# Attention in a vision tower: new orders of the same work on four engines

**Profile.** The page is one execution under the profiler, slowest core; times in us unless marked ns, Lnnn a source line. Parts: engine busy times, 40 slices in busy tenths (PEclk is TensorE's granted clock), DMA queues, the critical chain, the costliest instruction groups (busy, mean ns, idle before and its releaser), DMA issues. The chain is left out here.

```text
span 2005.6 us, 41743 instructions
## 1 busy us (share of the span) xinstructions
PE 1836.5 (92%) x12324; PEld 1276.9 (64%) x12324; DVE 1412.6 (70%) x4191; ACT 749.2 (37%) x1800; POOL 1014.8 (51%) x709
## 2 busy tenths in 40 slices
PE   5778879999999999999999999999729999999997
PEld 2344446666666666666666666666518888888886
DVE  6888825777777777687786787777736767665654
ACT  4666623333333323323333333333214434444443
POOL 0000037677776777777777777677522222344343
PEclk8776679999999999999999999999959999999999
DMA  8999740000000100000000001000046555576662
GB/s 345 384 364 362 290 131 17 27 30 27 27 29 27 35 21 30 32 27 27 29 26 27 29 26 32 24 29 25 19 129 206 180 197 168 184 250 218 205 220 72
DMA packets 135263, 226.91 MB, mean 113 GB/s; under 512 B 35454, under 2 KB 103815, under 8 KB 135022
## 3 DMA queue, kind: packets, MB, share of 16 engines
q1 hardware_dynamic: 118862, 203.90, 29.8%
q0 software_dynamic: 14928, 20.88, 3.1%
q10 hardware_dynamic: 1360, 1.00, 0.2%
HBM read 180.53 MB, written 37.28 MB: 109 GB/s over the span
## 5 line engine op out<-in xcount | busy, mean ns | idle before, releaser
L955 POOL TENSOR_TENSOR att_swapped<-att_swapped,att_sin_t 128x784 f32<-128x784 f32 x192 | 355.6, 1852 | 416.5 <-ACT att_swapped L865 415.7
L963 POOL TENSOR_TENSOR att_rot<-att_rot,att_swapped 128x784 f32<-128x784 f32 x192 | 355.7, 1853 | 96.4 <-DVE att_rot L1041 91.0
L668 PE MATMUL pj<-att_x,att_wqk 128*128 128x392 f32 x768 | 298.8, 512 | 10.0 <-DMA att_sin_t<-in_c_sin 10.0
L865 ACT ACTIVATE att_swapped<-pj 128x784 f32<-128x784 f32 x192 | 158.0, 823 | 373.3 <-PE pj L676 295.6
L1722 POOL DMA_INDIRECT out<-ffn_y,ffn_token x112 | 115.0, 1027 | 280.3 <-DVE ffn_y L1468 255.1
L738 PEld LDWEIGHTS s_bank<-att_rot 64*128 64x128 f32 (+1 forms) x3072 | 211.4, 162 | 60.2 <-issue 11.2
L1051 DVE TENSOR_TENSOR att_sm<-s_bank,att_mask 128x528 f32<-128x528 f32 x192 | 135.7, 707 | 155.8 <-PE s_bank L738 113.1
L1693 ACT ACTIVATE ffn_hid<-ffn_h,ffn_b 128x256 f32<-128x256 f32 x336 | 134.9, 474 | 281.2 <-PE ffn_h L1605 279.8
L1618 PE MATMUL ffn_o<-ffn_w,ffn_hid 128*128 128x192 f32 x1344 | 229.2, 327 | 0.0
L1618 PEld LDWEIGHTS ffn_o<-ffn_w,ffn_hid 128*128 128x128 f32 x1344 | 217.0, 190 | 0.6 <-issue 0.3
L738 PE MATMUL s_bank<-att_rot 64*128 64x196 f32 (+1 forms) x3072 | 211.1, 276 | 5.5 <-POOL att_rot L963 5.5
(11 more groups left out here) (167 smaller groups left out, 2751.9 us busy)
## 6 DMA issues: line engine op xcount, KB each, us to landing
tok_patches<-in_patches SPq DMA_DIRECT2D x98, 768.0 KB, 6.3
ffn_w<-in_w SPq DMA_DIRECT2D x112, 576.0 KB
att_x<-xT SPq DMA_DIRECT2D x32, 392.0 KB, 2.8
ffn_rows<-dispatched SPq DMA_DIRECT2D x56, 196.0 KB, 2.8
h_rows<-tok_hs SPq DMA_DIRECT2D x98, 96.5 KB, 5.6
att_hres<-h_rows SPq DMA_DIRECT2D x32, 193.0 KB
ffn_b<-in_b SPq DMA_DIRECT2D x56, 96.0 KB
ffn_fix_rows<-dispatched SPq DMA_DIRECT2D x24, 196.0 KB
```

What stands on the lines that cost most here:

```text
L668: ins = pe.matmul(out(side), lhs(side, slice(0, 128), 1 - side, side), rhs(side, slice(0, 128), 1 - side, side), start=first, stop=not first)
L865: act.activation(swapped[:, n % 2].rearrange("p t i n -> p t (i n)"), pj[QK_SLOT[n]][:, ::-1, 0:2 * N], ACT.Copy).then_inc(qk_swapped, 1)
L955: pool.tensor_tensor(swapped[:, n % 2], swapped[:, n % 2], sin_t[:, n % 2].unsqueeze(2).broadcast_to([128, 2, 2, N]), ALU.mult).then_inc(q ...
L963: pool.tensor_tensor(dst, dst, swapped[:, n % 2], ALU.add).then_inc(qk_rotated, 1)
```

**Starting point.**

| | before |
|---|---|
| median of 3 runs | 2009.73 us |
| the profiled execution | 2007.67 us, span 2005.6 us |
| busy TensorE / VectorE / GpSimd / ScalarE, whole span | 92% / 70% / 51% / 37% |
| first and last start of a query or key projection on TensorE | 264.1 and 1431.0 us |
| TensorE busy in 600 to 800, 800 to 1000, 1000 to 1200 us | 192.50, 194.44, 191.73 us of 200 each |
| VectorE busy in the same | 151.97, 148.56, 153.54 us |
| GpSimd busy in the same | 143.04, 145.28, 144.81 us |
| granted TensorE clock in the same | 1.00 (full speed) |

**Reference program.**

```python
def _L0_attn_ref(x, Wq, Wk, Wv, Wg, Wo, gn_weight, gn_bias):      # x (64, 196, 192), after a layernorm
    H, DQK, DV = 6, 128, 64
    Q = _xpos((x @ Wq).reshape(B, T, H, DQK), 1.0)                # rotary with decay
    K = _xpos((x @ Wk).reshape(B, T, H, DQK), -1.0)
    V = (x @ Wv).reshape(B, T, H, DV)
    scores = jnp.einsum('bihd,bjhd->bhij', Q, K) * DQK ** (-0.5)
    scores = scores * _decay_mask(T)[None]                        # causal, no softmax
    concat = jnp.einsum('bhij,bjhv->bihv', scores, V).reshape(B, T, H * DV)
    g = concat.transpose(0, 2, 1).reshape(B, H, DV, T)
    g = (g - mean) / jnp.sqrt(var + 1e-05)                        # over (DV, T); then weight and bias, and back: normed
    return normed * jax.nn.silu(x @ Wg) @ Wo
```

**Change tried.** Only the order of calls in the `pair` functions of four engines is changed, the PSUM buffer of units 4 and 5 and of the two value products, and the waits that follow from both. Each operation and its shape stay as they were.

```diff
@@ -562,7 +562,7 @@
         s_bank = ctx.enter_context(nc.psum_tensor("s_bank", [128, 2, 512], F32))
         o_bank = ctx.enter_context(nc.psum_tensor("o_bank", [128, 512], F32))
         m_bank = ctx.enter_context(nc.psum_tensor("m_bank", [128, 512], F32))
-        QK_SLOT, G_SLOT = (0, 1, 0, 1, 1, 0), (0, 1)
+        QK_SLOT, V_SLOT, G_SLOT = (0, 1, 0, 1, 0, 1), (1, 0), (0, 1)
 
         qk_weights_in, weights_in = sem("qk_weights_in"), sem("weights_in")
         ones_made = sem("ones_made")
@@ -686,16 +686,18 @@
                 bank = pj[QK_SLOT[n]]
                 if n == 0:
                     if later(p):
-                        pe.wait_ge(qk_straight, p * 6)
+                        pe.wait_ge(g_gated, p * 2 - 1)
                 elif n == 1:
                     if later(p):
                         pe.wait_ge(g_gated, p * 2)
-                elif n < 4:
-                    pe.wait_ge(qk_straight, p * 6 + (n - 1))
+                elif n == 2:
+                    pe.wait_ge(qk_straight, p * 6 + 1)
+                elif n == 3:
+                    pe.wait_ge(qk_straight, p * 6 + 2)
                 elif n == 4:
-                    pe.wait_ge(v_copied, p * 2 + 2)
-                else:
-                    pe.wait_ge(g_gated, p * 2 + 1)
+                    pe.wait_ge(qk_straight, p * 6 + 3)
+                elif n == 5:
+                    pe.wait_ge(v_copied, p * 2 + 1)
                 product(lambda side: bank[:, side, 0:2 * N],
                         lambda side, at, c, k: wqk[at, n, k],
                         lambda side, at, c, k: x[at, par, c].rearrange("p i n -> p (i n)"),
@@ -703,8 +705,11 @@
 
             def values(p, par, i, wide_first):
 
-                bank = pj[i]
-                pe.wait_ge(qk_straight, p * 6 + (3 + i))
+                bank = pj[V_SLOT[i]]
+                if i == 0:
+                    pe.wait_ge(qk_straight, p * 6 + 4)
+                else:
+                    pe.wait_ge(qk_straight, p * 6 + 5)
                 product(lambda side: bank[0:CHUNKS[side].stop - CHUNKS[side].start, side, 0:H * DV + E],
                         lambda side, at, c, k: x[at, par, c, i, CHUNKS[side]],
                         lambda side, at, c, k: wv[at, k],
@@ -714,9 +719,9 @@
 
                 bank = pj[G_SLOT[part]]
                 if part == 0:
-                    pe.wait_ge(v_copied, p * 2 + 1)
+                    pe.wait_ge(v_copied, p * 2 + 2)
                 else:
-                    pe.wait_ge(qk_straight, p * 6 + 5)
+                    pe.wait_ge(qk_straight, p * 6 + 6)
 
                 def moving(side, at, c, k):
                     return x[at, par, c].rearrange("p i n -> p (i n)") if part == 0 else x[at, par, c, side]
@@ -743,8 +748,10 @@
                 pe.wait_ge(s_decayed, p * 6 + (2 * hp + 2))
                 if hp:
                     pe.wait_ge(o_copied, p * 3 + hp)
-                elif later(p):
-                    pe.wait_ge(stats_read, p)
+                else:
+                    pe.wait_ge(v_copied, p * 2 + 2)
+                    if later(p):
+                        pe.wait_ge(stats_read, p)
                 for i in range(2):
                     for t, keys in enumerate(CHUNKS):
                         for j in range(2):
@@ -803,44 +810,45 @@
             def pair(r, par):
                 p = r * 2 + par
                 now, gated, added, routed = live(p), live(p - 1), live(p - 2), live(p - 3)
-                if now:
-                    pe.wait_ge(x_in[par], r * 16 + 16)
-                    project(p, par, 0, True)
                 if gated:
                     scores(p - 1, 1 - par, 2, 0)
                 if now:
-                    project(p, par, 1, False)
+                    pe.wait_ge(x_in[par], r * 16 + 16)
+                    project(p, par, 0, False)
                 if added:
                     project_out(p - 2, par, 0)
+                if now:
+                    project(p, par, 1, True)
                 if gated:
                     scores(p - 1, 1 - par, 2, 1)
                 if now:
                     project(p, par, 2, False)
+                if added:
+                    project_out(p - 2, par, 1)
+                if now:
+                    project(p, par, 3, True)
+                    scores(p, par, 0, 0)
                 if gated:
                     outputs(p - 1, 2)
-                if added:
-                    project_out(p - 2, par, 1)
-                if now:
-                    project(p, par, 3, True)
-                    scores(p, par, 0, 0)
+                if now:
+                    project(p, par, 4, False)
                     if not later(p):
                         pe.wait_ge(weights_in, ALL_IN)
                         fold_switch()
-                    values(p, par, 0, False)
+                    values(p, par, 0, True)
+                    scores(p, par, 0, 1)
+                    values(p, par, 1, False)
+                if gated:
+                    group_statistics(p - 1)
                 if routed:
                     prefix(p - 3)
-                if gated:
-                    group_statistics(p - 1)
-                if now:
-                    values(p, par, 1, True)
-                    scores(p, par, 0, 1)
-                    gates(p, par, 0, False)
-                    project(p, par, 4, True)
+                if now:
+                    project(p, par, 5, True)
                     scores(p, par, 1, 0)
                     outputs(p, 0)
-                    project(p, par, 5, True)
+                    gates(p, par, 0, True)
                     scores(p, par, 1, 1)
-                    gates(p, par, 1, True)
+                    gates(p, par, 1, False)
                     outputs(p, 1)
 
             pe.wait_ge(ones_made, 1)
@@ -884,7 +892,7 @@
 
                     act.wait_ge(o_made, p * 3)
                     act.wait_ge(z_scaled, p)
-                act.activation(v[:, i], pj[i][:, :, 0:H * DV + E], ACT.Copy).then_inc(v_copied, 1)
+                act.activation(v[:, i], pj[V_SLOT[i]][:, :, 0:H * DV + E], ACT.Copy).then_inc(v_copied, 1)
 
             def half_tanh(p, par, part):
 
@@ -910,30 +918,29 @@
             def pair(r, par):
                 p = r * 2 + par
                 now, gated, added, routed = live(p), live(p - 1), live(p - 2), live(p - 3)
+                if routed:
+                    exponentiate(p - 3, 1 - par)
                 if now:
                     swap(p, 0)
                     swap(p, 1)
+                    swap(p, 2)
+                    swap(p, 3)
+                    swap(p, 4)
                 if gated:
                     copy_outputs(p - 1, 1 - par, 2)
                 if now:
-                    swap(p, 2)
-                if routed:
-                    exponentiate(p - 3, 1 - par)
-                if now:
-                    swap(p, 3)
                     copy_values(p, 0)
                     copy_values(p, 1)
-                    half_tanh(p, par, 0)
-                    swap(p, 4)
                     swap(p, 5)
                     copy_outputs(p, par, 0)
                 if gated:
                     normalize_outputs(p - 1, 1 - par, 0)
                 if now:
-                    half_tanh(p, par, 1)
+                    half_tanh(p, par, 0)
                 if gated:
                     normalize_outputs(p - 1, 1 - par, 1)
                 if now:
+                    half_tanh(p, par, 1)
                     copy_outputs(p, par, 1)
 
             for r in range(2):
@@ -985,20 +992,19 @@
                 if gated:
                     scale_logits(r - 1 + par, p - 1, 1 - par)
                 if now:
+                    rotate(p, par, 0)
                     turn(p, 1)
-                    rotate(p, par, 0)
                     rotate(p, par, 1)
                     turn(p, 2)
                     rotate(p, par, 2)
                     turn(p, 3)
                     rotate(p, par, 3)
+                    turn(p, 4)
+                    turn(p, 5)
+                    rotate(p, par, 4)
+                    rotate(p, par, 5)
                 if routed:
                     dispatch(p - 3, 1 - par)
-                if now:
-                    turn(p, 4)
-                    rotate(p, par, 4)
-                    turn(p, 5)
-                    rotate(p, par, 5)
 
             pool.wait_ge(qk_weights_in, QK_IN)
             for r in range(2):
@@ -1186,72 +1192,71 @@
             def pair(r, par):
                 p = r * 2 + par
                 now, gated, added, routed = live(p), live(p - 1), live(p - 2), live(p - 3)
+                if routed:
+                    shift_logits(p - 3, 1 - par)
                 if gated:
                     decay(p - 1, 2, 0)
                 if routed:
-                    shift_logits(p - 3, 1 - par)
+                    choose_experts(p - 3)
                 if now:
                     straighten(p, par, 0)
+                if routed:
```

(103 more changed lines are left out.)

**Predicted.** TensorE was taken to set the pace in the attention, with only its waits changing: new idle of 1.1 to 1.4 us a pair against 1.12 gave 0 to 9 us longer, likeliest 3, so 2013 us, range 1999 to 2032.

**Effect.** The edit cost 3.3% of the run time.

| | before | after |
|---|---|---|
| median | 2010.49 us (4 runs) | 2076.86 us (4 runs, 2076.02 to 2078.63) |
| ratio | | 1.0331, 95% interval 1.0313 to 1.0349 |
| span of the profiled execution | 2005.6 us | 2073.3 us |
| TensorE busy, 600 to 1200 us | 578.67 us | 554.05 us |
| VectorE busy, 600 to 1200 us | 454.07 us | 401.63 us |

The change costs 66 us, about 2 us for each of the 32 pairs. (The last two rows are sums of three windows of 200 us.) VectorE is busy for less of the time than before, and yet TensorE waits for it more.

The account below looks back on a forecast made before the run.

Parts of the forecast that it names:

- the work of TensorE: Attention matmuls: same products per pair and 14 turns between 64-row and 128-row products, so only TensorE's waits can change.
- its new wait: TensorE's second value product waits for unit 4's straightening, behind head-pair 0's second scores: 1.08 us idle in every pair.
- the balance with the waits that go: TensorE: 1.1 to 1.4 us new idle a pair against 1.12 in two vanishing straightening waits; 0 to 9 us longer.
- the other places looked safe by 0.6 us or more: TensorE's waits outside the value products and unit 2: margins of 0.6 us or more, two places named.
- the gated outputs before the first output projection: First named safe place: gated outputs needed ahead of the first output projection, with 0.6 us or more to spare.
- the last rotation before the next pair's scores: Second named safe place, where dispatch now precedes the first turn: 0.6 us or more to spare.
- the way to faster: VectorE's small operations shorten where GpSimd rests; value product idles about 0.9 us; 0.2 us a pair less, about 2003 us.

**Why the prediction was wrong.**

**The main cause of the loss.** The new orders put GpSimd's last two rotations beside the three small products with which VectorE makes the scales of the group normalization. Two of these are held until a rotation ends: 1.73 and 1.77 us where the kernel before had 0.18 and 0.17, 3.1 us more in every pair, just ahead of the masking and the normalization that TensorE's next products wait for. The kernel took 2076.86 us with this and 2012.52 us when GpSimd only waited for the scales before it rotated; the kernel before took 2010.5 us. So 64 of the 66 us come from it.

**Right: the work of TensorE, and its new wait.** The forecast was that TensorE's products stay as they are, with 14 turns a pair between 64-row and 128-row products (the traces show 14 in both kernels), and that the second value product would stand idle 1.08 us in every pair behind the straightening of unit 4. It stood idle 1.15 us. Letting the scores run ahead of both value products removed that wait and 28 us (2048.42 us).

**Right: the balance with the waits that go.** I set 1.1 to 1.4 us of new idle time a pair against 1.12 us before, and gave 2013 us. With the rotations held back until the scales were made, the kernel took 2012.52 us, and TensorE's matmuls waited for 21.9 us between 600 and 1200 us against 21.3 before. The balance was right; that 2013 is met within 1 us is luck, since the sum left 9 us open and that kernel makes GpSimd wait where the forecast one did not.

**Wrong: "the other places looked safe by 0.6 us or more".** This step failed: it put the new waits at all other places at nothing. Its margin is given without working, and it names two places, the gated outputs before the first output projection and the last rotation before the next pair's scores; neither the masking of the last scores nor the way from the scales over the normalization and the gates to the next unit 0 is among them. About 0.2 us for each product of the scales, their duration in the kernel before, holds only where no rotation runs beside them: there GpSimd was issuing the dispatch just then. Held for 3.1 us, VectorE used up any margin of 0.6 us, and TensorE lost 2 us a pair (64 us over 32 pairs). Of the two named places the first shows no wait of TensorE for gated outputs; the second cost 4.2 us between 600 and 1200 us, and 0.6 with the rotations held back.

**Half right: the way to faster.** I wrote that small operations of VectorE would shorten where GpSimd rests. They did: the first product of the logits fell from 1.25 to 0.19 us and that of the chosen experts from 1.69 to 0.19. That did not make the kernel faster, as the hold outweighed it, and the value product idled 1.15 us and not the hoped 0.9. I did not ask the same question the other way: which small operations come to stand beside a rotation. The profile before had the answer, since a product of 32 numbers a partition took 1.68 us there and ended (822.19 us) with the rotation beside it (822.14).

**How the delay reached TensorE.** Two ways: VectorE masks the last scores late, and ScalarE gets the scales late, so that the normalization, the gates behind it, and the next pair's unit 0 are late. The second way alone is enough: with the scales made after the masking, the second outputs' wait for masked scores went, TensorE's wait for the gates grew from 0.25 to 1.4 us a pair, and the kernel took 2086.45 us. What the first way would cost by itself is not shown.

**What the busy share hid.** From 600 to 1200 us VectorE was busy for 454 us before and 402 us after, and for 371 us with the rotations held back, at the pace of the kernel before. The held time counts as busy; less of it in sum, but where TensorE waits for what follows, made the kernel 3.3% slower.

**What to carry to other kernels.**

Before reordering two engines, look in the trace for operations that take several times what their size asks for and end together with one of the other engine: their duration belongs to the neighbour, and it changes when either moves. Cost each small operation of VectorE beside what GpSimd will be doing in the new order, above all in the stretch that ends a pipeline stage. Where they collide, a wait that lets the short operation go first can cost the long one 0.5 us and save the pipeline 2 us a pair, as it did here.

**What the runs showed of the hardware.**

- The VectorE products of the scales, the logits and the chosen experts (6 or 32 numbers a partition, both inputs in SBUF) took 0.15 to 0.20 us when GpSimd did no tensor operation, and 1.7 us when a rotation of 1.84 us had just begun; the held ones ended within 0.05 us of the rotation. The straightening, with one input in PSUM, took 0.95 to 0.98 us whether a rotation ran or not. While GpSimd issued the dispatch, the small products took 0.17 to 0.19 us.
- The Trainium skill, "SBUF — State Buffer", section "Who interferes with whom", says that a VectorE instruction with two SBUF inputs contends with a GpSimd instruction that reads SBUF, that one with at most one SBUF input does not unless it runs in a performance mode that uses two ports, and that the ports which the two engines share are an exclusive lock, with the order of issue deciding who blocks. The traces agree, with the 1.73 and 1.77 us and the 0.97 us above; that the shared ports are the cause was not separated from the timing here.
- One input in SBUF is not always enough to go free. In the kernel before, the `tensor_scalar` that clamps the variances (128x6, one tensor input, in SBUF) took 0.57 us with a rotation running and ended 0.03 us behind it, and one of the square root's seed (128x10) took 0.41 us beside the dispatch; in the changed kernel, with GpSimd at rest, both took 0.17.
- The gating product (128x1176, two tensors in SBUF) took 1.67 us before, with a rotation running for another 0.43 us as it began, and 1.38 us after, with no tensor operation of GpSimd beside it. It lost 0.29 us of the 0.43. The small held products do as much: they end 0.02 to 0.05 us behind the rotation although they take about 0.18 us alone, so some 0.14 us of an operation (an estimate from these numbers) pass during the hold.
- At the start of every second pair VectorE stands for about 3 us for which the profile names no releaser: 3.02 us ahead of one masking of scores in the kernel before, 1.30 and 2.21 us ahead of two small operations in the changed one. One pass of the loop is two pairs, so it comes once a pass. What causes it was not tried. In the kernel before, both this pause and the 1.40 us wait of unit 2 came 7 times between 600 and 1200 us, and where a pair was read closely they came together.
